# Language-model tower on one Trainium2 core: RoPE attention rebuilt beside the MoE, PSUM shared out anew, query rounds moved from VectorE to GpSimd

## Chip, cores and metric

One core of one Trainium2 chip runs the whole program in one launch. The metric is device time in microseconds (us) of that core. TensorE is called PE in the rows, VectorE DVE, ScalarE ACT, GpSimd POOL and SyncE SP; PEld is TensorE's loading of weights.

## What is computed

Sequences: 64 of T = 128 tokens with C = 64 channels. Token coordinates go through three small normed layers, then one additive attention with residual, then one transformer block:

```python
# attention of the tower: G = 2 groups of 32 channels
attn = einsum('bqkgd,d->bqkg', relu(Qg - Kg), w_mlp) + b_mlp[0]
attn = softmax(relu(attn), axis=2)
h = h + einsum('bqkg,bkdg->bqdg', attn, Vg)
# block: h + ffn(layernorm(h)); in the ffn, 4 query heads, 2 key heads, 16 channels each
q = q * cos + rotate_half(q) * sin          # and k alike
x = x + softmax(causal(q k^T / 4)) v @ wo.T
probs = softmax(rmsnorm(x) @ router.T)      # 8 experts, 2 taken
out = sum_e weights[e] * (silu(f @ w1[e].T) * (f @ w3[e].T)) @ w2[e].T
```

`relu(q - k)` is the dear part: 128 x 128 x 64 differences for each sequence, which no matrix product gives.

## The kernel before

The 64 sequences are 32 pairs, and two pairs ("a" and "b") make one of 16 groups. A pair's additive attention holds the channels of its two sequences on the 128 partitions. Its queries go by in eight **query rounds**: each builds a 128 x 2048 piece of max(q, k) or relu(q - k) in `ring` (four slots per round) and TensorE sums it over the channels with the signs of `w_mlp` into one PSUM bank per pair. `ROUNDS` says who builds a round: "v" is one VectorE instruction over 2048 columns (`mx`, L1049), "g" sixteen GpSimd instructions over 128 (`pm`, L836), "a" sixteen ScalarE ones (`rl`, L733). The v and g rounds are read by TensorE as two fp16 halves (L509), the a rounds as fp32 (L516), always with 32 output columns per matmul, four of them side by side. `front_norm`, `front_mm` and `front_split` (L477 to L484, L712 to L723, L1036, L1040) make q, k and v of a pair, in a PSUM bank `pA` of its own; `soft_*` and `pair_add` (L739 to L750, L524, L529, L1057 to L1069) end it.

The block then takes a group of four sequences (names `f_*`). `f_tr`, `f_v` transpose and make values; `f_q`, `f_k` (L470) make q, its rotated twin, k and its twin with eight fp32 matmuls of 256 columns over all 128 rows, half of whose weights are zero; VectorE multiplies by cosine and sine (L1008, L1009) and adds (L1098, L1106), GpSimd adds the last two heads of k (L869). `f_sc` (L560, L562), `f_max`, `f_exp`, `f_turn` (L567, L767), `f_val` (L572) and `f_weigh` are attention for four sequences, each in a bank of `pF`. `f_yt`, `f_wo` end it. `f_xs` splits the normed input into fp16 high and low parts, 64 rows each. In `f_h` an expert step n of 11 multiplies them by w1 and w3, each in a high and a low part: four fp16 matmuls of 512 columns (L607, L608, L611, L612), then ScalarE's silu (L792) and VectorE's product (L1151). `f_e` (L620, L1156) multiplies by w2, `f_s` (L877 to L885) sums the experts, `top2` weights them.

`ORDER` holds for each engine a written list of these steps for one turn of a loop over groups; "f_h.3-1" is step 3 of the group before, "rnd.0:a+1" the first round of pair a of the next group. The engines run their lists in order and meet at semaphores only. The first row of TensorE's list, GpSimd's first row, and two waits inside `f_h`:

```python
"f_v-1 f_q-1 f_k-1 rnd.4:a rnd.5:a rnd.6:a rnd.7:a rnd.8:a rnd.0:b rnd.1:b front_mm:a+1 f_sc.0-1 "
"f_ke-1 pm.0:b f_norm-1 pm.1:b pm.2:b pm.3:b front_stat:b+1 f_rms-1 pm.0:a+1 front_stat:a+2 pm.1:a+1 "
nth(pe, "f_sg", g, NT, n - 1)
nth(pe, "f_hh", g, NT, n - 1)
```

By the waits w1's matmuls for step n want the silu of step n-2 done, w3's the product of n-2, since the steps take two pairs of banks in turn.

## Time and profile before

| what | value |
|---|---|
| median of 3 runs | 1165.87 us (1164.37 to 1168.31) |
| profiled execution | 1170.24 us, its span 1168.5 us |
| mean granted TensorE clock | 0.885 of full speed |
| busy: PE, DVE, POOL, ACT | 969.9, 923.8, 758.9, 716.0 us |

How to read the rows: times are us unless marked ns; "x8" counts instructions; what stands after "|" or in brackets is idle time of the engine just before and who ended it. An fp32 matmul shows as two MATMUL instructions. A matmul's length includes its way through the array, so the next one of a stream starts before the last has ended.

### The profile page before, as it was taken

The page shows a single profiled execution, that of the slowest core. Times are in us where ns is not written, and L with a number is a line of the kernel's source. Part 1 is how long each engine was busy: PE and PEld are TensorE (multiplying, and loading weights), DVE is VectorE, ACT ScalarE, POOL GpSimd, SP SyncE. Part 2 cuts the span into 40 slices and gives each one's busy share as a digit, 9 for nine tenths or more (in the row PEclk, how much of TensorE's full clock was granted, in tenths as well). Part 3 has the DMA queues.
Part 4 walks back from the last instruction along what each step waited for, and adds up shares of the span by engine and source line. Part 5 has one row for each costly group of instructions (what it writes and reads, how often), then busy time and mean ns, then how long its engine had stood idle before and what let it go on. Part 6 is the DMA issues. An engine that isn't in the chain of part 4 may idle for free.

```text
span 1168.5 us, 21469 instructions
## 1 busy us (share of the span) xinstructions
PE 969.9 (83%) x6714; PEld 613.2 (52%) x6714; DVE 923.8 (79%) x1917; ACT 716.0 (61%) x2117; POOL 758.9 (65%) x932
## 2 busy tenths in 40 slices
PE   4456988888898888889898888998888988898867
PEld 3313636565655636465554636565554636565634
DVE  5878787878879787978879797888879787876644
ACT  3356775848385775848476775748486774846332
POOL 5488847668584957667484857668494847756221
PEclk9756789898979999897989999798989989897969
DMA  3200000000000000000000000000000000000000
GB/s 124 64 25 6 3 8 4 10 3 11 2 11 2 2 11 2 9 2 11 2 7 7 2 11 2 9 2 11 2 5 8 2 9 1 10 1 10 5 1 6
DMA packets 22714, 12.43 MB, mean 11 GB/s; under 512 B 9704, under 2 KB 22272, under 8 KB 22424
## 3 DMA queue, kind: packets, MB, share of 16 engines
q1 hardware_dynamic: 22680, 12.01, 3.6%
q8 instruction: 17, 0.28, 0.1%
q14 instruction: 17, 0.14, 0.0%
HBM read 7.81 MB, written 4.19 MB: 10 GB/s over the span
## 4 chain that ended last, share of the span: by engine, by line
PE 43%; DVE 24%; ACT 18%; issue 11%; POOL 3%; DMA 0%; DVEq 0%; ACTq 0%; SPq 0%; POOLq 0%
DVE ring L1049 8%; PE pT L509 6%; PE pF L620 5%; PE pF L470 5%; PE pT L516 5%; PE pF L572 5%; ACT ring L733 5%; DVE hh L1151 4%; PE pF L560 3%; ACT fp L762 3%; ACT sg L792 3%; PE pT L529 2%; PE pF L584 2%; POOL ring L836 2%; ACT L792 2%
## 5 line engine op out<-in xcount | busy, mean ns | idle before, releaser
L836 POOL TENSOR_SCALAR ring<-pk 128x128 f32<-128x128 f32 x512 | 411.9, 820 | 9.6 <-PE pT L509 4.0
L1049 DVE TENSOR_TENSOR ring<-pk 128x2048 f32<-128x2048 f32 x160 | 369.5, 2321 | 7.8 <-ACT pk L723 6.7
L733 ACT ACTIVATE ring<-qk 128x128 f32<-128x128 f32 x1024 | 320.1, 408 | 55.6 <-PE pT L516 55.6
L620 PE MATMUL pF<-W,hh 128*128 128x128 f32 x1408 | 168.9, 278 | 22.9 <-DVE oe L1156 12.3
L620 PEld LDWEIGHTS pF<-W,hh 128*128 128x128 f32 x1408 | 160.5, 192 | 32.2 <-DVE oe L1156 18.7
L792 ACT ACTIVATE sg<-pF 128x512 f32<-128x512 f32 x176 | 103.4, 596 | 61.2 <-PE pF L612 58.7
L509 PE MATMUL pT<-ring,sg 128*32 128x512 f16 x1536 | 126.7, 454 | 10.0 <-DVE ring L1049 5.9
L1151 DVE TENSOR_TENSOR hh<-sg,pF 128x512 f32<-128x512 f32 x176 | 117.0, 683 | 19.2 <-ACT sg L792 18.9
L877 POOL TENSOR_TENSOR o<-oe 128x512 f32<-128x512 f32 x32 | 68.2, 2132 | 88.3 <-DVE oe L1156 88.3
L753 ACT ACTIVATE fxT<-pF 128x256 f32<-128x256 f32 x16 | 6.1, 384 | 181.2 <-PE pF L536 181.2
L572 PE MATMUL pF<-vf,r 128*128 128x17 f32 x512 | 85.2, 307 | 12.2 <-ACT r L767 12.1
L572 PEld LDWEIGHTS pF<-vf,r 128*128 128x128 f32 x512 | 80.4, 243 | 23.9 <-ACT r L767 23.9
L560 PE MATMUL pF<-ke,qe 128*128 128x512 f32 x128 | 69.1, 622 | 28.1 <-issue 20.5
L607 PE MATMUL pF<-xsT,w1h 128*128 128x512 f16 x176 | 69.9, 397 | 26.7 <-ACT sg L792 26.7
L762 ACT ACTIVATE fp<-pF,fnm 128x128 f32<-128x128 f32 x256 | 72.3, 396 | 26.5 <-DVE fnm L1113 25.0
L509 PEld LDWEIGHTS pT<-ring,sg 128*32 128x32 f16 x1536 | 41.0, 106 | 87.5 <-issue 50.7
L611 PE MATMUL pF<-xsT,w3h 128*128 128x512 f16 x176 | 69.9, 397 | 17.1 <-DVE hh L1151 12.2
L847 POOL TENSOR_TENSOR frr<-fu,half 128x4 f32<-128x4 f32 x16 | 18.3, 1141 | 94.2 <-DVE fu L1085 94.2
L516 PE MATMUL pT<-ring,sg 128*32 128x512 f32 x512 | 77.6, 682 | 0.0
L608 PE MATMUL pF<-xsT,w1l 128*128 128x512 f16 x176 | 69.6, 396 | 0.0
L1110 DVE TENSOR_REDUCE fmx<-pF 128x4 f32<-128x512 f32 x64 | 44.3, 691 | 32.0 <-PE pF L562 31.8
L612 PE MATMUL pF<-xsT,w3l 128*128 128x512 f16 x176 | 68.2, 388 | 0.0
(187 smaller groups left out, 1724.5 us busy)
## 6 DMA issues: line engine op xcount, KB each, us to landing
h_scratch<-ring SPq DMA_DIRECT2D x8, 256.0 KB, 2.5
hin<-h_scratch SPq DMA_DIRECT2D x32, 64.0 KB, 1.8
...
```

Of the source, the lines that this page charges most:

```text
L509: last = nc.tensor.matmul(bank(s)[32 * j:32 * j + 32, :], sg16[:, 32 * r:32 * r + 32], halves(ring[:, 4 * r + j, :])[:, :, part_of], start ...
L516: last = nc.tensor.matmul(bank(s)[32 * j:32 * j + 32, :], sg32[:, 32 * r:32 * r + 32], ring[:, 4 * r + j, :], start=False, stop=n == NR - ...
L560: nc.tensor.matmul(pF[n][:], qe[:, n, :], ke[:, n, :, :].rearrange("p h t -> p (h t)"), start=True, stop=False)
L572: last = nc.tensor.matmul(pF[n][:, KW * h:KW * h + KW], fpT[n][:, h, :], vf[:, n, h * NKV // NH, :], start=True, stop=True)
L607: nc.tensor.matmul(one[:], w1h[:, n, :], xsT[:], start=True, stop=False)
L620: last = nc.tensor.matmul(pF[n % 2][:, C * e0:C * e0 + 2 * C], hh[:, t, 128 * n:128 * n + 128], w("w2")[:, P * t:P * t + P], start=t == 0, ...
L733: ins = nc.scalar.activation(ring[:, 4 * r + j, T * i:T * i + T], qk[s][:, T:2 * T], ACT.Relu, bias=qk[s][:, q:q + 1], scale=-1.0)
L762: last = nc.scalar.activation(fp[n][:, h, :], pF[n][:, T * h:T * h + T], ACT.Exp, bias=fnm[n][:, h:h + 1], scale=HD ** -0.5)
L792: nc.scalar.activation(sg[n % 2][:], pF[2 * (n % 2)][:], ACT.Silu).then_inc(S["f_sg"], 1)
L836: ins = nc.gpsimd.tensor_scalar(ring[:, 4 * r + j, T * i:T * i + T], pk[s][:, T:2 * T], ABOVE, pk[s][:, q:q + 1], ALU.min, ALU.max)
L1049: nc.vector.tensor_tensor(ring[:, 4 * r:4 * r + 4, :].rearrange("p j (i t) -> p j i t", i=4), pk[s][:, 0:T].rearrange("p (i j v) -> p v j ...
L1151: nc.vector.tensor_tensor(hh[:, n, :], sg[n % 2][:], pF[2 * (n % 2) + 1][:], ALU.mult).then_inc(S["f_hh"], 1)
```

## The change

- Rounds: per pair three on VectorE, three on GpSimd, two on ScalarE; GpSimd's share grows from one to three. The order in which TensorE takes them (`ISSUE`) changes.
- Keys in PSUM: `front_key` copies the 128 x 128 keys of a pair into a PSUM bank `pK`, and `mx` reads its keys there; its other operand stays in SBUF. GpSimd still reads `pk`.
- PSUM: `pT` now also takes `front_*` of a pair (from the third pair on) before that pair's rounds; `pY` is two banks for all of RoPE attention, `pH` three banks for the MoE. Attention of two sequences at a time.
- RoPE: weights and twin lie in the two halves of each head's 32 rows, so `f_qk` has four matmuls of 256 columns over 64 rows each; VectorE multiplies once for q (`csq`) and once for k (`cs`); one matmul `f_kk` adds and spreads k, and ScalarE copies it out (`f_ke`). The add of q falls into the score matmul.
- Values: `f_val` puts weights of 32 columns and moves the transposed scores, 32 matmuls of 128 columns in place of 16 of 17; the sums come out spread over the head's rows, so `f_weigh` takes a reciprocal of 128 x 128, and `f_yt` goes. `f_max` writes the negated maximum at once.
- MoE: inputs and weights stay fp32; w1 lies on rows 0 to 63 and w3 on rows 64 to 127, and a step is two fp32 matmuls of 512 columns. With three banks step n waits for the silu of step n-1 and the product of n-2. `f_xs` becomes eight fp32 matmuls, `f_route` four. The top-2 chain has 17 links, dealt out singly over VectorE's list.
- `ORDER` is new for every engine and spans up to three groups behind ("f_h.8-2"); the MoE steps and the attention matmuls stand between rounds.
- Prologue: GpSimd no longer splits w1 and w3; eight small loads of cosine and sine and four of `wo` are added on SP's queue, and VectorE waits for the former before its first norm. The weights w1, w3 come in two loads.

```diff
-ROUNDS = "vvvvvgaa"
+ROUNDS = "vvvgggaa"
...
-ISSUE = [0, 1, 2, 6, 3, 4, 5, 7]
+ISSUE = [0,3,6,1,4,2,7,5]
...
-            sp.dma_start(w13raw[:, 0:2 * NT * P], w13).then_inc(S["ld_w13"], 16)
+            for b in range(2):
+                rows = slice(C * b, C * b + C)
+                sp.dma_start(wh[rows, :], w13[rows, NT * P * b:NT * P * b + NT * P]).then_inc(S["ld_w13"], 16)
+            for h in range(NH):
+                for i, name in enumerate(("cos", "sin")):
+                    sp.dma_start(cs[HP * h + HD * i:HP * h + HD * i + HD, :],
+                                 kf[HP * h:HP * h + HD, KCOL[name][0]:KCOL[name][1]]).then_inc(S["ld_cs"], 16)
+            sp.wait_ge(S["w_wo"], 1)
+            for h in range(NH):
+                sp.dma_start(wo32[HP * h:HP * h + HD, :],
+                             wts[HD * h:HD * h + HD, WCOL["wo"][0]:WCOL["wo"][0] + C]).then_inc(S["ld_wo"], 16)
...
-                elif part == "f_q":
-                    project(0, pF[3])
+                elif part == "f_qk":
                     pe.wait_ge(S["f_va"], g + 1)
-                    project(1, pF[2]).then_inc(S["f_q"], 1)
-                elif part == "f_k":
-                    before(pe, "f_oe", g, 4)
-                    project(2, pF[0])
-                    project(3, pF[1]).then_inc(S["f_k"], 1)
+                    before(pe, "f_res", g, 1)
+                    for m in range(2):
+                        for b in range(2):
+                            rows = slice(C * b, C * b + C)
+                            last = nc.tensor.matmul(half_y(b)[:, 256 * m:256 * m + 256], ropew[rows, 2 * m, b, :],
+                                                    fxT[rows, :, :], start=True, stop=True)
+                    last.then_inc(S["f_proj"], 1)
+                elif part == "f_kk":
+                    pe.wait_ge(S["f_qe"], g + 1)
+                    pe.wait_ge(S["f_rk"], g + 1)
+                    nc.tensor.matmul(half_y(0), twin[:], rk[:].rearrange("p n t -> p (n t)"),
...
-                        pe.wait_ge(S["f_kep"], g + 1)
-                        pe.wait_ge(S["f_krope"], g + 1)
-                    nc.tensor.matmul(pF[n][:], qe[:, n, :], ke[:, n, :, :].rearrange("p h t -> p (h t)"),
+                    elif n >= 2:
+                        nth(pe, "f_y", g, 4, n - 1)
+                    nc.tensor.matmul(heads(n), qe[:, n, :], ke[:, n, :, :].rearrange("p h t -> p (h t)"),
                                      start=True, stop=False)
-                    nc.tensor.matmul(pF[n][:], identb[:], maskb[:].unsqueeze(1).to_broadcast([P, NH, T]),
...
-                        last = nc.tensor.matmul(pF[n][:, KW * h:KW * h + KW], fpT[n][:, h, :],
-                                                vf[:, n, h * NKV // NH, :], start=True, stop=True)
+                    for at in range(2):
+                        for h in range(NH):
+                            values = ones32[:, 0:HP] if at else vf[:, n, h * NKV // NH, :]
+                            last = nc.tensor.matmul(heads(n)[HP * h:HP * h + HP, T * at:T * at + T], values,
+                                                    fpT[n % 2][:, h, :], start=True, stop=True, skip_group_check=True)
                     last.then_inc(S["f_pv"], 1)
...
-                elif part == "f_wo":
-                    pe.wait_ge(S["f_yT"], g + 1)
-                    for i in range(2):
-                        last = nc.tensor.matmul(pF[0][:, 256 + 128 * i:384 + 128 * i], yT[:, i, :], w("wo"),
+                    for n in range(4):
+                        last = nc.tensor.matmul(half_y(1)[:, C * n:C * n + C], yT[:, n, :], wo32[:],
                                                 start=True, stop=True)
                     last.then_inc(S["f_wo"], 1)
...
+                    if not (isinstance(g, int) and g == 0):
+                        pe.wait_ge(S["f_oe"], g * 4 - 2)
                     for b in range(4):
-                        last = nc.tensor.transpose(pF[1][:].bitcast(F16)[:, 128 * b:128 * b + 128],
-                                                   xs[:, b, :, :].rearrange("p a c -> p (a c)"), hc("ident"))
+                        for rows in (slice(0, C), slice(C, P)):
+                            last = nc.tensor.matmul(pH[0][rows, 128 * b:128 * b + 128], x2[:, b, :], k("ident"),
...
-                    one, three = pF[2 * (n % 2)], pF[2 * (n % 2) + 1]
+                    if n == 0:
+                        pe.wait_ge(S["f_xsT"], g + 1)
+                        before(pe, "f_oe", g, 4)
+                    else:
+                        nth(pe, "f_sg", g, NT, n)
                     if n == 1:
                         pe.wait_ge(S["f_la"], g + 1)
                     if n >= 2:
-                        nth(pe, "f_sg", g, NT, n - 1)
-                    nc.tensor.matmul(one[:], w1h[:, n, :], xsT[:], start=True, stop=False)
-                    nc.tensor.matmul(one[:], w1l[:, n, :], xsT[:], start=False, stop=True)
-                    if n >= 2:
                         nth(pe, "f_hh", g, NT, n - 1)
-                    nc.tensor.matmul(three[:], w3h[:, n, :], xsT[:], start=True, stop=False)
-                    nc.tensor.matmul(three[:], w3l[:, n, :], xsT[:], start=False, stop=True).then_inc(S["f_h13"], 1)
+                    nc.tensor.matmul(one(n)[:], wh[0:C, P * n:P * n + P], xsT[0:C, :], start=True, stop=True)
+                    nc.tensor.matmul(three(n)[:], wh[C:P, P * n:P * n + P], xsT[C:P, :],
+                                     start=True, stop=True).then_inc(S["f_h13"], 1)
...
                         nth(pe, "f_hh", g, NT, NT)
-                    elif n >= 2:
-                        nth(pe, "f_oe", g, 4, n - 1)
...
+                elif part == "f_ke":
+                    act.wait_ge(S["f_kk"], g + 1)
+                    for h in range(NH):
+                        rows = slice(HP * h, HP * h + HP)
+                        last = nc.scalar.activation(ke[rows, :, h, :], half_y(0)[rows, :].rearrange(
+                            "p (n t) -> p n t", n=4), ACT.Copy)
+                    last.then_inc(S["f_ke"], 1)
...
+                elif part == "front_key":
+                    dve.wait_ge(S["a_hi"], p + 1)
+                    dve.wait_ge(S["a_lo"], p + 1)
+                    nc.vector.tensor_copy(keys(s), pk[s][:, T:2 * T]).then_inc(S["a_key"], 1)
...
-                        dve.wait_ge(S["a_hi"], p + 1)
-                        dve.wait_ge(S["a_lo"], p + 1)
+                        dve.wait_ge(S["a_key"], p + 1)
...
+                        keys(s).unsqueeze(1).unsqueeze(1).to_broadcast([P, 4, 4, T]),
                         ALU.max).then_inc(S["i_mx"], 1)
...
-                elif part == "f_rotq":
-                    dve.wait_ge(S["f_q"], g + 1)
-                    rotate(pF[3], pF[2], r1, r2).then_inc(S["f_qrope"], 1)
                 elif part == "f_qe":
-                    dve.wait_ge(S["f_qrope"], g + 1)
-                    nc.vector.tensor_tensor(qe[:], r1[:], r2[:], ALU.add).then_inc(S["f_qe"], 1)
-                elif part == "f_rotk":
-                    dve.wait_ge(S["f_k"], g + 1)
-                    rotate(pF[0], pF[1], r3, r4).then_inc(S["f_krope"], 1)
-                elif part == "f_ke":
-                    dve.wait_ge(S["f_krope"], g + 1)
-                    for h in range(2):
-                        rows = slice(HP * h, HP * h + HP)
-                        last = nc.vector.tensor_tensor(ke[rows, :, h, :], r3[rows], r4[rows], ALU.add)
-                    last.then_inc(S["f_ke"], 1)
+                    dve.wait_ge(S["f_proj"], g + 1)
+                    rotate(qe, 0, csq).then_inc(S["f_qe"], 1)
+                elif part == "f_rk":
+                    dve.wait_ge(S["f_proj"], g + 1)
+                    rotate(rk, 1, cs).then_inc(S["f_rk"], 1)
...
-                    pv = pF[n][:, 0:NH * KW].rearrange("p (h v) -> p h v", v=KW)
-                    nc.vector.reciprocal(frd[n][:], pv[:, :, HD]).then_inc(S["f_rd"], 1)
+                    nc.vector.reciprocal(frd[n % 2][:], heads(n)[:, T:2 * T]).then_inc(S["f_rd"], 1)
                     nth(dve, "f_rd", g, 4, n + 1)
-                    nc.vector.tensor_tensor(y[:, n, :].rearrange("p (h d) -> p h d", h=NH), pv[:, :, 0:HD],
-                                            frd[n][:].unsqueeze(2).to_broadcast([P, NH, HD]),
+                    nc.vector.tensor_tensor(yT[:, n, :], heads(n)[:, 0:T], frd[n % 2][:],
                                             ALU.mult).then_inc(S["f_y"], 1)
```

**TensorE in the MoE steps, inside the loop.** Before (`pF` with its number is the bank; L607 and L608 are w1, L611 and L612 w3):

```order
L611 MATMUL pF3<-xsT,w3h 128x512
L612 MATMUL pF3<-xsT,w3l 128x512
...
L607 MATMUL pF0<-xsT,w1h 128x512
L608 MATMUL pF0<-xsT,w1l 128x512
L611 MATMUL pF1<-xsT,w3h 128x512
L612 MATMUL pF1<-xsT,w3l 128x512
...
L607 MATMUL pF2<-xsT,w1h 128x512
L608 MATMUL pF2<-xsT,w1l 128x512
```

After (L639 is w1, L640 w3; L534 and L541 are rounds, L520 opens a pair, L590 and L592 are scores):

```order
L534 MATMUL pT<-ring,sg16 32x512 x8
...
L639 MATMUL pH2<-xsT,wh 128x512
L640 MATMUL pH0<-xsT,wh 128x512
...
L541 MATMUL pT<-ring,sg32 32x512 x4
...
L534 MATMUL pT<-ring,sg16 32x512 x8
L520 MATMUL pT<-pk1,nk16 32x512 x8
...
L639 MATMUL pH1<-xsT,wh 128x512
L640 MATMUL pH2<-xsT,wh 128x512
L590 MATMUL pY<-ke,qe 128x512
L592 MATMUL pY<-maskb,identb 128x512
L590 MATMUL pY<-ke,qe 128x512
L592 MATMUL pY<-maskb,identb 128x512
```

Eight of the eleven steps stood one behind another; now each has a round or attention work before the next.

**GpSimd, inside the loop, from a pair's first GpSimd round.** Before:

```order
L833 TENSOR_TENSOR pause_p<-half 128x1
L836 TENSOR_SCALAR ring<-pk 128x128 x4
...
L842 TENSOR_TENSOR ve<-mv,K 128x2
L844 TENSOR_TENSOR rstd<-ve,half 128x2
L836 TENSOR_SCALAR ring<-pk 128x128 x4
L847 TENSOR_TENSOR frr<-fu,half 128x4
L836 TENSOR_SCALAR ring<-pk 128x128 x8
```

After:

```order
L865 TENSOR_TENSOR pause_p<-half 128x1
L868 TENSOR_SCALAR ring<-pk 128x128 x16
...
L865 TENSOR_TENSOR pause_p<-half 128x1
L868 TENSOR_SCALAR ring<-pk 128x128 x16
...
L865 TENSOR_TENSOR pause_p<-half 128x1
L868 TENSOR_SCALAR ring<-pk 128x128 x8
...
L898 TENSOR_TENSOR o<-oe 128x512
...
L899 TENSOR_TENSOR o<-o 128x256
...
L900 TENSOR_TENSOR o<-o 128x128
...
L906 TENSOR_TENSOR fo<-res,o 128x128
L868 TENSOR_SCALAR ring<-pk 128x128 x4
L879 TENSOR_TENSOR frr<-fu,half 128x4
```

Sixteen instructions of L836 make one round; where a pair had one such row-set it now has three (x16, x16 and 8 + 4 + 4), with the sums of the experts between them.

## Rows read from the trace of the kernel before

**Rows 1.** Busy time (count) by engine, clock, DMA share, GB/s, of one stretch.

```profile
282.10:876.00 593.90, 519.65 (x3734) 329.16 (x3730) 494.73 (x1037) 391.12 (x1171) 408.26 (x513) 0.91 0.02 6
```

**Rows 2.** Waits of TensorE in that stretch: us in total, times, longest.

```profile
PE pF L607 <- ACT sg L792: 16.5, 9, 1.8
...
PE pF L620 <- DVE oe L1156: 7.7, 9, 0.9
...
PE pF L572 <- ACT r L767: 7.2, 15, 0.6
```

**Rows 3.** TensorE in order of time, in the MoE loop (start, length).

```profile
424.42 0.39 PE L607 MATMUL pF<-xsT,w1h 128*128 128x512 f16 x1 [1.83 <-ACT sg L792]
...
432.35 0.38 PE L607 MATMUL pF<-xsT,w1h 128*128 128x512 f16 x1
...
433.22 0.38 PE L607 MATMUL pF<-xsT,w1h 128*128 128x512 f16 x1
...
435.51 1.10 PE L509 MATMUL pT<-ring,sg 128*32 128x512 f16 x16
```

**Rows 4.** TensorE in order of time, round a router step.

```profile
418.90 0.17 PE L598 MATMUL pF<-wrl,xsT 128*128 128x8 f16 x1
419.00 0.64 PE L509 MATMUL pT<-ring,sg 128*32 128x512 f16 x8
```

**Rows 5.** TensorE in order of time, RoPE attention.

```profile
450.07 3.67 PE L470 MATMUL pF<-fxT,W 128*128 128x256 f32 x16
453.67 1.06 PE L516 MATMUL pT<-ring,sg 128*32 128x512 f32 x8
454.56 1.54 PE L509 MATMUL pT<-ring,sg 128*32 128x512 f16 x24
...
461.32 1.02 PE L560 MATMUL pF<-ke,qe 128*128 128x512 f32 x2
462.18 0.38 PE L562 MATMUL pF<-maskb,identb 128*128 128x512 bf16 x1
...
466.44 1.07 PE L572 MATMUL pF<-vf,r 128*128 128x17 f32 x8 [0.41 <-ACT r L767]
```

**Rows 6.** VectorE by line, 282.1 to 876.0 us: busy, mean ns | idle before.

```profile
L1049 DVE TENSOR_TENSOR ring<-pk 128x2048 f32<-128x2048 f32 x90 | 208.1, 2320 | 4.2 <-ACT pk L723 4.0
...
L1106 DVE TENSOR_TENSOR ke<-r 32x512 f32<-32x512 f32 x18 | 12.9, 717 | 0.1
L1008 DVE TENSOR_TENSOR r<-pF,K 128x512 f32<-128x512 f32 x18 | 12.5, 692 | 25.9 <-PE pF L470 25.9
...
L1117 DVE RECIPROCAL frd<-pF 128x4 f32<-128x4 f32 x36 | 6.2, 172 | 0.9 <-PE pF L572 0.9
```

**Rows 7.** GpSimd in order of time, two stretches.

```profile
165.60 1.42 POOL L836 TENSOR_SCALAR ring<-pk 128x128 f32<-128x128 f32 x4
...
464.44 12.51 POOL L836 TENSOR_SCALAR ring<-pk 128x128 f32<-128x128 f32 x12
```

**Rows 8.** VectorE in order of time, the same two stretches.

```profile
166.13 0.69 DVE L1151 TENSOR_TENSOR hh<-sg,pF 128x512 f32<-128x512 f32 x1 [0.49 <-ACT sg L792]
...
465.58 4.64 DVE L1049 TENSOR_TENSOR ring<-pk 128x2048 f32<-128x2048 f32 x2
```

**Rows 9.** ScalarE by line, 282.1 to 876.0 us.

```profile
L767 ACT ACTIVATE r<-pF 128x512 f32<-128x512 f32 x36 | 23.0, 676 | 0.3
...
L792 ACT ACT_TABLE_LOAD x9 | 11.5, 1283 | 0.2
```

**Rows 10.** VectorE reciprocals of the prologue, by form, 11 to 62 us.

```profile
L982 DVE RECIPROCAL prs<-psd 128x8 f32<-128x8 f32 x8 | 1.5, 189 | 0.0
...
L982 DVE RECIPROCAL prs<-psd 128x32 f32<-128x32 f32 x2 | 0.7, 348 | 1.1 <-ACT psd L655 1.1
```

**Rows 11.** VectorE in order of time: the first and the last group enter the FFN.

```profile
113.38 1.43 DVE L1090 TENSOR_SCALAR fxr<-h,fmv,frr 128x64 f32<-128x64 f32 x4 [0.91 <-POOL frr L847]
...
1096.41 0.98 DVE L1090 TENSOR_SCALAR fxr<-h,fmv,frr 128x64 f32<-128x64 f32 x4
```

More of the change, by code:

```diff
@@ L241, in tower @@
         pT = ps("pT", [P, 1024])
-        pA = ps("pA", [P, 512])
-        pQ = ps("pQ", [P, 512])
-        pF = [ps(f"pF{s}", [P, 512]) for s in range(4)]
+        pK = ps("pK", [P, 512])
+        pY = ps("pY", [P, 1024])
+        pH = [ps(f"pH{s}", [P, 512]) for s in range(3)]
         arena = ring[:, :, :].rearrange("p a b -> p (a b)")
@@ L323, in bank, with front, half_y, heads @@
             return pT[:, 512 * s:512 * s + 512]
+        def front(p, s):
+            return half_y(p) if isinstance(p, int) and p < 2 else bank(s)
+        def half_y(n):
+            return pY[:, 512 * n:512 * n + 512]
+        def heads(n):
+            return half_y((n + 1) % 2)
+        def keys(s):
+            return pK[:, T * s:T * s + T]
+        def one(n):
+            return pH[(1 + 2 * n) % 3]
+        def three(n):
+            return pH[(2 + 2 * n) % 3]
+        def mixed(n):
+            return pH[(2 * NT + 1 + n) % 3]
         def halves(x):
```

307 lines of the change are left out of this document (143 added, 164 removed), and 40 rows, old and new, of the table ORDER.

## Prediction

> **What bounds the kernel now.** I read first the busy time by stretch, then TensorE's waits, then the order of time inside one group. The stretch from 282.1 to 876.0 us holds nine groups [rows 1], so a group costs 593.9 / 9 = 66.0 us. In it TensorE is busy 519.7 / 9 = 57.7 us, VectorE 55.0, GpSimd 45.4 and ScalarE 43.5. TensorE and VectorE together set the pace, and each waits for the other: TensorE stands idle 66.0 - 57.7 = 8.3 us per group. The waits name the places [rows 2]: w1's matmuls of a MoE step wait for silu (16.5 / 9 = 1.8 us), the w2 stage for VectorE's emptying of its bank (7.7 / 9 = 0.9), the value matmuls for the copy of the turned scores (7.2 / 9 = 0.8). In the MoE loop nine steps and the value matmuls of a pair take 435.51 - 424.42 = 11.1 us, while one step of a stream takes 433.22 - 432.35 = 0.87 [rows 3]; 9 x 0.87 is 7.8, so some 2.5 us go to the chain TensorE, ScalarE, VectorE, and part of that hides in "busy", because a matmul's length includes its way through the array.
>
> Outside the repeating part, the first group enters the FFN at 113.4 us and the last at 1096.4 [rows 11]: (1096.4 - 113.4) / 15 = 65.5 us per group, and 72.1 us of tail to the end of the span, 1168.5.
>
> **The change on VectorE, per group.** Rounds: ten of 2.32 us [rows 6] become six. The second operand is in PSUM; the product of silu, also one operand in each memory, takes 0.69 us for 512 columns [rows 8], a quarter of a round's columns, so I keep the price: 4 x 2.3 = -9.2. Key copies: two of 128 x 128, between the 0.17 us of a 4-column and the 0.69 of a 512-column instruction [rows 6, 8]; I take 0.25, +0.5. RoPE: four multiplications like L1008 at 0.69 and the add of q, alike in size, and the two additions of k at 0.72 [rows 6] are 4.9 us; two multiplications remain, 1.4: -3.5. Reciprocals: 128 columns instead of 4. From 8 to 32 columns the time rises from 0.189 to 0.348 us [rows 10], 0.0066 per column, so 128 give 0.348 + 96 x 0.0066 = 0.98; four make 3.9 for 4 x 0.17 [rows 6]: +3.2. Its bounds are 0.35 and 1.3 each. Smaller edits (no second scaling after the maximum, no fp16 split of the input, a shorter top-2 chain) take about 2 us away. Sum: 55.0 - 9.2 + 0.5 - 3.5 + 3.2 - 2.0 = **44 us**.
>
> **On GpSimd.** Its 128-column instruction has two prices. Four take 1.42 us (0.36 each) where VectorE runs only the silu product beside them [rows 7, 8]; twelve take 12.5 us where VectorE runs its rounds, two of which (4.64 us) stand as one block from 465.58. A GpSimd instruction beside a round lasts as long as the round. With keys in PSUM I expect the first price: 96 x 0.36 = 34.6 us for the rounds, instead of 25 us for 32. The rest of its work is 45.4 - 25 = 20.4; the add of k (some 3 us) goes, and the sums of the experts and the pauses lose their blocked time (some 4): **48 us**.
>
> **On ScalarE.** `f_ke` adds four copies of 512 columns at up to 0.68 [rows 9], but streams overlap: +2.4. The order puts Exp work twice among the silus, so four table loads per group instead of two (nine of L792 in nine groups [rows 9], and L745 has as many), 1.28 each: +2.6. Minus one copy (0.4): **48 us**.
>
> **On TensorE.** MoE step: a 512-column fp32 matmul takes 462.18 - 461.32 = 0.86 us [rows 5]. If w1 on rows 0 to 63 and w3 on rows 64 to 127 run side by side, a step costs 0.86 for today's 0.87; if not, 1.72. The nearest row is that of the fp32 rounds: eight instructions, four matmuls side by side in the columns, take 454.56 - 453.67 = 0.89, that is one matmul's time. Rows instead of columns are no row of this trace, so 0.86 and 1.72 are both ends, and I take 0.86: 0. Values: eight instructions take 1.07 us, of which 0.17 is the way through that an 8-column matmul shows [rows 4, 5], so four sequences are 3.6. The new ones are 64 instructions of 128 columns; at a quarter of a 512-column one, 0.43 / 4 = 0.11, they are 7 us one by one and 1.8 four side by side; I take 2, by the fp32 rounds: -1.6. Projections: 453.67 - 450.07 = 3.6 us for sixteen instructions [rows 5]; eight over half the rows are 0.9 to 1.8: -2.3. `f_kk`: +0.9. Router and input transposes in fp32: 8 instructions, and 16 two side by side, at 0.11 are 1.8, against some 0.6 now: +1.2. No `f_yt`: -0.5. Then the changes of shape: the first 32-column matmul starts 0.10 us after an 8-column one [rows 4]. The loop had 10 changes between 128-column, 32-column and half-row matmuls, the new list has 33: +23 x 0.1 = +2.3. It speaks against the change, and the Trainium skill (TensorEngine Tiling, Key Properties) says so too: a change of tiling mode drains the engine. With the rule the sum stands as it is; without it, at no cost per change, the whole would be 2.3 x 15 = 35 us shorter. Sum on TensorE: -1.6 - 2.3 + 0.9 + 1.2 - 0.5 + 2.3 = 0: **57.7 us**, unchanged.
>
> So TensorE alone sets the pace, and the gain is in its idle time. The three others are at 44 to 48 us, ten below it. I expect the MoE steps, now with a round between each two, to give back 2.5 us, the w2 stage with its third bank and the value waits 1 each: -4.5 of 8.3, which leaves **61.5 us** per group, 4.5 less than 66.0 in the repeating part and 4.0 less than the 65.5 between the FFN entries; I take 4.2 x 15 = **-63 us**.
>
> **The ends.** Up to 113.4 us the rounds of the first group are VectorE's; four fewer are 9.2 us, and I take -8 (bounds 0 and -12). VectorE now waits for small loads before its first norm, which no row prices: 0 to 5, I take +3. The tail: the last group's scores, MoE steps and w2 stage fall into two further turns, beside the group before, while only 72.1 us stand there now: +5 to +15, I take +6. Sum: -63 - 8 + 3 + 6 = -62. The profiled execution took 1170.2 us, so 1108.2; the median is 4.4 below that execution: **1104 us**.
>
> **Rivals.**
> 1. *The two halves of a MoE step don't overlap fully* (slower). Each step then costs up to 0.86 more, 11 steps x 15 groups x 0.86 = +142: 1246 us. It decides from 62 / 165 = 0.38 us per step. For it: no row shows row halves side by side. Against: columns do it without loss. Half an overlap (+0.43) gives +71, 1175. The Trainium skill (TensorE: Matmul & The Clock Gate, Measured speedup vs the span model) gives four row tiles 3.07 times the speed of one; by that ratio an estimate for the step is 0.86 / 0.77 = 1.12 and the total about 1147, still faster. No run here shows it yet. Chance 0.11.
> 2. *Waits only move.* Three banks make step n wait for silu n-1 (before: n-2), attention has two banks where it had four, and `front_*` waits until its bank's pair is added. If TensorE's idle time stays 8.3, the group costs 66: 1104 + 63 = 1167; with half of it, 1135. For it: silu takes its turn behind rounds on ScalarE. Chance 0.17, between 1135 and 1190.
> 3. *GpSimd stays blocked* although keys are in PSUM, since `mx` still reads queries from SBUF. Then 6 x 2.3 = 13.8 us come onto 48, 62, and with some waits 66 to 67 per group: 1104 + 5 x 15 = about 1180. Against: [rows 7, 8], where the silu product blocks nothing. Chance 0.04.
> 4. *The waits nearly go.* Idle 3 to 4 us and a clock nearer full than 0.91 [rows 1]: 57 us per group, 1104 - 4.5 x 15 = 1036. Chance 0.17.
>
> The forecast has 0.51. A measurement of this kernel tells a change from none at about 0.3%, 3.5 us. Faster: 0.51 + 0.17 + half of rival 2 (0.09) = 0.77; same 0.05 (rivals 2 and 3); slower 0.11 + 0.04 + 0.03 = 0.18. The range 1040 to 1180 leaves out half of rival 4 and rival 1's full price, about 0.2.
>
> **What would show it.** In the profile after: group spacing near 61.5; TensorE busy over 90% there, VectorE about 44 us, GpSimd and ScalarE 48 per group; a mean of 0.36 to 0.4 us for the GpSimd instruction, 2.3 for the round on VectorE; w1's and w3's matmuls of a step starting together, a step in 0.86; four table loads per group; reciprocals near 1 us. Wrong would be: w3's start 0.4 or 0.86 after w1's (rival 1); a GpSimd mean over 0.7 (rival 3); TensorE idle over 7 us per group, behind silu or the copies (rival 2).

## The result, and the profile after

| what | before | after |
|---|---|---|
| median | 1165.12 us (4 runs) | 1033.30 us (4 runs, 1032.21 to 1039.00) |
| ratio, 95% interval | | 0.887 (0.884 to 0.891) |
| profiled execution | 1170.24 | 1032.33, its span 1030.5 us |
| first group enters the FFN | 113.4 | 113.1 |
| last group enters the FFN | 1096.4 | 916.4 |
| from there to the end of the span | 72.1 | 114.1 |

The change takes 11.3% away; -62 us was forecast, -132 came, and 1033.3 lies below the range. From one FFN entry to the next the kernel takes (916.4 - 113.1) / 15 = 53.6 us for 65.5: -179.7 in all. The start gives -0.3, the tail +42.0. The sum, -138.0, is the difference of the two profiled executions (-137.9).

Busy time by stretch, ten groups in the middle of the kernel after (columns as in [rows 1]):

```profile
321.90:863.80 541.90, 524.48 (x4543) 302.79 (x4542) 448.16 (x981) 477.20 (x1352) 477.07 (x1218) 1.00 0.03 7
```

A group takes 54.2 us. TensorE is busy 52.4 of them, VectorE 44.8, ScalarE 47.7, GpSimd 47.7. So TensorE is at work 97% of the time, and its clock is 1.00 where [rows 1] have 0.91. Its waits in that stretch (us in total, times, longest), but for one of 0.2 us:

```profile
PE pY L577 <- DVE res L1139: 7.8, 10, 0.8
PE pH L639 <- ACT sg L824: 5.9, 10, 0.6
```

The clock row of the page after, 40 slices of 25.8 us:

```profile
PEclk9856688999999999999999999999999999998856
```

From the 8th slice to the 36th none is lower than 9, and in steps of 12 us each reads 1.00 from 168 to 910 us. Before, no group was free of half clock (1.2 GHz). Three groups of the kernel before, after which the pattern repeats:

```profile
441.70:506.40 64.70, 55.78 (x417) 35.06 (x416) 54.79 (x116) 43.31 (x130) 45.44 (x58) 0.95 0.02 6
506.40:573.90 67.50, 60.34 (x416) 37.94 (x415) 55.15 (x115) 43.73 (x130) 44.97 (x58) 0.87 0.02 6
573.90:639.70 65.80, 57.15 (x417) 36.70 (x416) 54.94 (x117) 43.31 (x130) 45.63 (x58) 0.92 0.02 6
```

The same instructions cost TensorE 55.8 busy us at a mean clock of 0.95 and 60.3 at 0.87. A clock c over a stretch s means 2 x (1 - c) x s at half clock: 6.5, 17.6 and 10.5 us, 11.5 per group.

Groups of instructions by line, the same ten groups after (they answer to [rows 6, 7, 9, 10]):

```profile
L1072 DVE TENSOR_TENSOR ring<-pk,pK 128x2048 f32<-128x2048 f32 x60 | 136.6, 2277 | 0.0
...
L1128 DVE RECIPROCAL frd<-pY 128x128 f32<-128x128 f32 x40 | 38.1, 952 | 3.8 <-PE pY L604 3.8
...
L1064 DVE COPY pK<-pk 128x128 f32<-128x128 f32 x20 | 5.6, 282 | 0.0
...
L824 ACT ACT_TABLE_LOAD x20 | 25.7, 1283 | 0.4
...
L818 ACT ACT_TABLE_LOAD x10 | 12.8, 1283 | 0.2
L800 ACT ACT_TABLE_LOAD x10 | 12.8, 1283 | 0.2
...
L868 POOL TENSOR_SCALAR ring<-pk 128x128 f32<-128x128 f32 x962 | 341.1, 373 | 4.0 <-ACT pk L754 4.0
```

Rounds on VectorE 2.28 us (2.3 predicted), reciprocals 0.95 (0.98), copies 0.28 (0.25), four table loads per group as predicted, GpSimd's instruction 0.373 (0.36).

TensorE in order of time, one MoE step after (L639 is w1, L640 w3, L502 the next pair's transpose):

```profile
406.23 0.69 PE L639 MATMUL pH<-xsT,wh 64*128 64x512 f32 x1
406.24 0.69 PE L640 MATMUL pH<-xsT,wh 64*128 64x512 f32 x1
406.76 0.59 PE L639 MATMUL pH<-xsT,wh 64*128 64x512 f32 x1
406.77 0.59 PE L640 MATMUL pH<-xsT,wh 64*128 64x512 f32 x1
407.29 0.33 PE L502 MATMUL pT<-K,xn 128*128 128x128 f32 x1
```

w1 and w3 start within 0.01 us of each other. From the step's start to the next instruction it is 1.06 us: 0.53 for the first pass of the fp32 matmul, and 0.53 from the second to the next instruction, which is 0.43 for the pass and 0.10 for the change of shape. That a pass itself takes 0.43 shows where one step follows another; these rows are from the kernel of run 8 (L647 there is w1):

```profile
938.10 0.59 PE L647 MATMUL pH<-xsT,wh 64*128 64x512 f32 x1
...
938.53 0.59 PE L647 MATMUL pT<-xsT,wh 64*128 64x512 f32 x1
...
938.96 0.59 PE L647 MATMUL pT<-xsT,wh 64*128 64x512 f32 x1
```

### The profile page after: what moved, and what is told of

Its sections match the earlier page's. It is cut to its first block, busy times and chain, and to the rows that moved or that the text cites. A ratio compares the mean times of both kernels' runs of the same rounds, so it can differ in the third digit from the quotient of the medians.

```text
span 1030.5 us, 23627 instructions
## 1 busy us (share of the span) xinstructions
PE 906.9 (88%) x7354; PEld 523.2 (51%) x7354; DVE 756.3 (73%) x1649; ACT 784.9 (76%) x2197; POOL 777.2 (75%) x1945
## 4 chain that ended last, share of the span: by engine, by line
PE 50%; POOL 27%; ACT 9%; issue 6%; DVE 5%; DMA 1%; SPq 1%; POOLq 0%; ACTq 0%; DVEq 0%
POOL ring L868 16%; PE pH L639 16%; PE pT L534 6%; PE pY L590 4%; PE pH L649 3%; POOL o L898 3%; PE pT L541 3%; ACT ring L764 2%; PE pT L554 2%; POOL o L899 2%; ACT L824 2%; PE pY L597 2%; PE pH L619 2%; PE pY L577 2%; ACT sg L824 2%
## 5 line engine op out<-in xcount | busy, mean ns | idle before, releaser
L868 POOL TENSOR_SCALAR ring<-pk 128x128 f32<-128x128 f32 x1536 | 542.9, 372 | 15.1 <-ACT pk L754 13.0
L639 PE MATMUL pH<-xsT,wh 64*128 64x512 f32 x352 | 209.7, 677 | 24.8 <-ACT sg L824 20.1
L1072 DVE TENSOR_TENSOR ring<-pk,pK 128x2048 f32<-128x2048 f32 x96 | 218.4, 2278 | 0.5 <-DMA h_scratch<-ring 0.4
L640 PE MATMUL pH<-xsT,wh 64*128 64x512 f32 x352 | 209.9, 678 | 0.0
L1156 DVE TENSOR_TENSOR hh<-sg,pH 128x512 f32<-128x512 f32 x176 | 118.8, 682 | 70.5 <-ACT sg L824 69.0
L649 PE MATMUL pH<-W,hh 128*128 128x128 f32 x1408 | 169.1, 279 | 1.4 <-DVE hh L1156 1.4
L649 PEld LDWEIGHTS pH<-W,hh 128*128 128x128 f32 x1408 | 165.7, 195 | 8.7 <-issue 4.3
L824 ACT ACTIVATE sg<-pH 128x512 f32<-128x512 f32 x176 | 104.9, 596 | 70.7 <-PE pH L640 68.0
L534 PE MATMUL pT<-ring,sg 128*32 128x512 f16 x1536 | 120.7, 406 | 12.4 <-POOL ring L868 12.1
L639 PEld LDWEIGHTS pH<-xsT,wh 64*128 64x128 f32 x352 | 54.5, 194 | 116.6 <-ACT sg L824 78.5
L534 PEld LDWEIGHTS pT<-ring,sg 128*32 128x32 f16 x1536 | 28.9, 96 | 100.7 <-issue 61.2
L590 PE MATMUL pY<-ke,qe 128*128 128x512 f32 x128 | 70.6, 634 | 2.5 <-DVE yT L1130 2.0
L800 ACT ACTIVATE fp<-pY,fnm 128x128 f32<-128x128 f32 x256 | 70.5, 371 | 2.0 <-DVE fnm L1124 1.8
L541 PE MATMUL pT<-ring,sg 128*32 128x512 f32 x512 | 69.7, 619 | 1.8 <-ACT ring L764 1.8
L640 PEld LDWEIGHTS pH<-xsT,wh 64*128 64x128 f32 x352 | 54.5, 193 | 0.0
## 6 DMA issues: line engine op xcount, KB each, us to landing
W<-wts SPq DMA_DIRECT2D x1, 1508.0 KB, 10.6
wh<-w SPq DMA_DIRECT2D x2, 352.0 KB, 10.1
```

The costliest lines, as they stand in the source:

```text
L534: last = nc.tensor.matmul(bank(s)[32 * j:32 * j + 32, :], sg16[:, 32 * r:32 * r + 32], halves(ring[:, 4 * r + j, :])[:, :, part_of], start ...
L541: last = nc.tensor.matmul(bank(s)[32 * j:32 * j + 32, :], sg32[:, 32 * r:32 * r + 32], ring[:, 4 * r + j, :], start=False, stop=n == NR - ...
L590: nc.tensor.matmul(heads(n), qe[:, n, :], ke[:, n, :, :].rearrange("p h t -> p (h t)"), start=True, stop=False)
L639: nc.tensor.matmul(one(n)[:], wh[0:C, P * n:P * n + P], xsT[0:C, :], start=True, stop=True)
L640: nc.tensor.matmul(three(n)[:], wh[C:P, P * n:P * n + P], xsT[C:P, :], start=True, stop=True).then_inc(S["f_h13"], 1)
L649: last = nc.tensor.matmul(mixed(n)[:, C * e0:C * e0 + 2 * C], hh[:, t, 128 * n:128 * n + 128], w("w2")[:, P * t:P * t + P], start=t == 0, ...
```

## The experiments

Times are medians; the kernel before, run along with them, took 1165.75 to 1166.64. Unless a heading says otherwise, the edit is made to the changed kernel (1033.3). Of a long list only the changed stretch is printed.

**1. Keys in SBUF again.**

```diff
-                        keys(s).unsqueeze(1).unsqueeze(1).to_broadcast([P, 4, 4, T]),
+                        pk[s][:, T:2 * T].unsqueeze(1).unsqueeze(1).to_broadcast([P, 4, 4, T]),
```

> The changed kernel, but VectorE's rounds read their keys from SBUF again (the copy into PSUM stays). Theory A (TensorE is the pace maker at 54.2 us per group, and the half-clock stretches of before came with its idle time): each of the six rounds now holds one GpSimd instruction for 2.3 us in place of 0.37, +11.6 us on 47.7, so GpSimd sets 60 to 62 us per group; TensorE idles 7 us or more, half-clock stretches come back (granted clock 0.90 to 0.97 in the steady part) and its busy time rises from 52.4 to 54 or more; 1033 + 15 x 6.5 = about 1130 us. Rival B (the busy time fell only because the change took work away from TensorE): same pace by GpSimd, but TensorE busy stays 52.4 and the clock 1.00. Rival C (GpSimd was never held up by this): 1033 us.

1193.5 us, ratio 1.023 (1.020 to 1.026): slower than the kernel before. Two groups:

```profile
440.90:502.90 62.00, 52.85 (x454) 30.36 (x454) 45.23 (x99) 47.94 (x137) 60.70 (x123) 1.00 0.03 6
502.90:567.70 64.80, 57.20 (x454) 32.00 (x454) 45.76 (x99) 48.12 (x137) 60.35 (x123) 0.92 0.02 6
```

GpSimd's rounds over seven groups:

```profile
L868 POOL TENSOR_SCALAR ring<-pk 128x128 f32<-128x128 f32 x673 | 327.7, 504 | 0.0
```

Its mean instruction takes 504 ns for 373, it is busy 60.5 us per group (47.7 + 11.6 had been reckoned) and sets the pace. TensorE's busy time is 52.9 in the group at full clock and 57.2 in the one at 0.92, so rival B falls: its busy time hangs on the clock, not only on what the change took away. The half clock comes back with the idle time, as theory A says, though not in every group: the first one above idles 9.2 us and reads 1.00. The total is some 60 us above what I expected, since the steady group takes 64.8 us, 10.6 more and not 6.5.

**2. The halves of a MoE step one after the other.** This kernel leaves out the product with w3 and takes w1 twice.

```diff
-                    nc.tensor.matmul(three(n)[:], wh[C:P, P * n:P * n + P], xsT[C:P, :],
+                    nc.tensor.matmul(three(n)[:], wh[0:C, P * n:P * n + P], xsT[0:C, :],
```

> The changed kernel, but the second matmul of a MoE step takes its weights and inputs from rows 0 to 63 like the first (it multiplies by w1 again in place of w3), so the two can't lie side by side. Theory A (TensorE sets the pace, row halves overlap): a step goes from 1.06 us to about 1.75, +0.7 x 11 = +7.7 us per group, 62 us per group, with the tail +13: 1033 + 14 x 7.7 + 13 = 1154 us (1140 to 1175); clock stays 1.00 in the steady part. Rival (the halves gained nothing, or TensorE has slack): within 1% of 1033.

1233.6 us, far above the 1154 expected. The fastest of its four executions took 1202.7 us at a mean clock of 0.913, the other three 1232.9 to 1242.2 at 0.883 to 0.890; the trace is of the one with 1232.9. A step in order of time:

```profile
563.70 1.12 PE L639 MATMUL pH<-xsT,wh 64*128 64x512 f32 x2
564.66 1.02 PE L640 MATMUL pH<-xsT,wh 64*128 64x512 f32 x2
565.61 0.63 PE L534 MATMUL pT<-ring,sg 128*32 128x512 f16 x8
```

Two groups:

```profile
413.80:476.60 62.80, 61.65 (x455) 34.25 (x455) 44.54 (x99) 47.95 (x136) 47.98 (x123) 1.00 0.03 6
539.40:614.90 75.50, 74.42 (x458) 38.90 (x457) 44.63 (x99) 48.17 (x137) 47.67 (x122) 0.82 0.02 5
```

A step takes 565.61 - 563.70 = 1.91 us for 1.06, a group at full clock 62.8 for 54.2 (+8.6, foreseen +7.7). That is the price of rival 1 in full, and it shows that TensorE is the bound. What was not foreseen is the second group: TensorE idles 1.1 us in it, and yet the clock is 0.82. Read in steps of 3 us, TensorE is busy throughout from 554 us on, and the clock goes to half at about 575.5 and back at about 602. Four groups out of fifteen are like that or nearly so (67.6 to 75.5 us).

**3. Both matmuls of a step over all 128 rows**, to look at that. Each of the two then holds the sum of both products, so this kernel too leaves out part of the MoE.

```diff
-                    nc.tensor.matmul(one(n)[:], wh[0:C, P * n:P * n + P], xsT[0:C, :], start=True, stop=True)
-                    nc.tensor.matmul(three(n)[:], wh[C:P, P * n:P * n + P], xsT[C:P, :],
+                    nc.tensor.matmul(one(n)[:], wh[:, P * n:P * n + P], xsT[:, :], start=True, stop=True)
+                    nc.tensor.matmul(three(n)[:], wh[:, P * n:P * n + P], xsT[:, :],
```

> The changed kernel, but both matmuls of a MoE step run over all 128 rows (both give the sum of the w1 and the w3 product), one after the other. Meant for the half-clock stretches that the variant with both matmuls on rows 0 to 63 showed in a TensorE that idled only 1.1 us per group. Theory E (they come with how little of the array the long matmuls fill): same step of 1.8 us, steady groups of 62.5 us with clock 1.00 throughout, 1150 to 1165 us, runs close to one another. Rival (they come by chance at any full load): irregular half-clock stretches as there, 1200 us or more, runs 2 to 3% apart.

1150.4 us, ratio 0.986 (0.984 to 0.988), four runs within 3.2 us. A group:

```profile
410.30:472.30 62.00, 60.83 (x457) 34.81 (x456) 44.66 (x100) 47.93 (x137) 47.69 (x123) 1.00 0.03 6
```

A step in order of time:

```profile
434.38 1.12 PE L639 MATMUL pH<-xsT,wh 128*128 128x512 f32 x2
435.34 1.02 PE L640 MATMUL pH<-xsT,wh 128*128 128x512 f32 x2
```

The first matmul takes 0.96 us from start to start, as in run 2. The steady groups take 62.0 us at clock 1.00. So theory E stands as far as one pair of kernels can show it: with the long matmuls one after the other on half the rows the steady part fell to half clock four times in the trace, with all the rows never, and the mean clock is 0.953 in each of the four executions here, where even the fastest of run 2 has 0.913. The time is the one that theory E named (1150 to 1165).

**4. Five rounds on VectorE, one on GpSimd** (and the `mx` and `pm` entries of the lists to match).

```diff
-ROUNDS = "vvvgggaa"
+ROUNDS = "vvvvvgaa"
-ISSUE = [0,3,6,1,4,2,7,5]
+ISSUE = [0,1,6,2,3,4,7,5]
```

> The changed kernel with the old dealing of rounds: five on VectorE, one on GpSimd, two on ScalarE, orders adapted. Theory A (four rounds off VectorE are what lets TensorE run without waiting): VectorE has 44.8 + 4 x 2.28 = 53.9 us of work per group plus waits, so the group takes 57 to 60 us, TensorE idles 4 us or more and half-clock stretches return; the first group enters the FFN earlier since GpSimd no longer holds it up (105 us for 113); in all 1033 + 14 x 4 - 8 = about 1080 us (1060 to 1110). Rival (the new order alone gives the gain, VectorE's load doesn't matter): TensorE stays at 54.2 per group, 1025 to 1035 us.

1239.8 us, ratio 1.062 (1.059 to 1.066). Two groups:

```profile
441.30:507.60 66.30, 57.65 (x457) 33.00 (x456) 52.61 (x104) 47.76 (x137) 24.87 (x55) 0.92 0.02 6
507.60:578.40 70.80, 60.73 (x457) 34.30 (x456) 52.44 (x104) 47.93 (x136) 24.93 (x54) 0.88 0.02 6
```

TensorE's longest waits over three groups:

```profile
PE pT L534 <- DVE ring L1072: 21.5, 16, 2.2
```

VectorE's work is near what I reckoned (52.5 us for 53.9), but the group takes 66 to 71 and the kernel 130 us more than the range I gave: 21.5 / 3 = 7.2 us of TensorE's time per group go to waiting for a round. The first FFN entry, at 112.3, is hardly earlier than 113.1. In the order as adapted here the kernel needs VectorE with time to spare; whether another order could do with less was not tried.

**5. and 6. In the kernel before: keys in PSUM alone, then with the new dealing too** (`pQ` is a bank that is free after the prologue; the second has twelve `pm` entries per pair in place of four).

```diff
+                        nc.vector.tensor_copy(pQ[:, T * s:T * s + T], pk[s][:, T:2 * T]).then_inc(S["a_key"], 1)
...
-                        pk[s][:, T:2 * T].unsqueeze(1).unsqueeze(1).to_broadcast([P, 4, 4, T]),
+                        pQ[:, T * s:T * s + T].unsqueeze(1).unsqueeze(1).to_broadcast([P, 4, 4, T]),
...
-ROUNDS = "vvvvvgaa"
+ROUNDS = "vvvgggaa"
```

> The kernel before, with one part of the change alone: each pair's keys are copied into PSUM and VectorE's rounds read them there. Theory A: a GpSimd instruction beside a round falls from 2.3 to 0.37 us, but GpSimd (45 us of 66 per group) isn't waited for; VectorE gets 0.6 us more per group; 1160 to 1172 us, no difference. Rival (GpSimd's late sums and k additions hold up TensorE): 2 to 4 us less per group, 1110 to 1140.

1160.4 us, ratio 0.996 (0.994 to 0.999). GpSimd's instruction, nine groups:

```profile
L836 POOL TENSOR_SCALAR ring<-pk 128x128 f32<-128x128 f32 x288 | 111.8, 407 | 0.0
```

0.407 us for 0.796 before, and the groups still take 64.6, 67.6 and 65.8. What is won lies in the start: the first FFN entry is at 104.6 instead of 113.4, 8.8 of the 11.0 us between the two profiled spans (5.4 between the medians).

> The same, with the new dealing of rounds too (three VectorE, three GpSimd, two ScalarE) in the old order, layout and MoE. Theory A (freeing VectorE of four rounds is most of the gain, whatever the order): VectorE 46 us per group, TensorE's idle time halves to 4 and its half-clock time shrinks, 60 to 61 us per group, 1085 to 1100 us with a start held up by GpSimd. Rival D (the MoE steps in a block wait for silu and product all the same, and the old order keeps its waits): idle 7 us or more, 64 to 66 per group, 1145 to 1170 us.

1175.0 us, ratio 1.007 (1.005 to 1.009). Two groups:

```profile
444.90:511.30 66.40, 58.42 (x416) 36.64 (x415) 48.44 (x113) 43.55 (x130) 52.18 (x126) 0.90 0.02 6
511.30:577.80 66.50, 55.51 (x416) 35.19 (x415) 48.32 (x113) 43.67 (x130) 52.27 (x126) 0.95 0.02 6
```

VectorE has 18 us to spare per group, GpSimd 14, and nothing is won: TensorE idles 8.0 and 11.0 us. The first entry comes at 116.0, so the dealing costs the start 11.4 us. Theory A is wrong here; rival D has the mechanism right, and the time is 5 us above its range. The two groups also differ by 6.6 us at half clock and take the same time: here half clock costs busy time (58.4 us for 55.5) and no time of the kernel.

**7. Ten of the eleven MoE steps in one block** (the three lists reordered; on TensorE they now read

```diff
-"rnd.4:b+1 f_h.5-1 rnd.5:b+1 rnd.6:b+1 f_h.6-1 soft_pv:a+1 f_h.7-1 "
+"rnd.4:b+1 rnd.5:b+1 rnd.6:b+1 soft_pv:a+1 f_h.1-1 f_h.2-1 f_h.3-1 f_h.4-1 f_h.5-1 f_h.6-1 f_h.7-1 "
```

and the next turn begins with `f_h.8-2 f_h.9-2 f_h.10-2`).

> The changed kernel with ten of its eleven MoE steps standing in one block again (the lists of TensorE, ScalarE and VectorE reordered, nothing else). Theory D (the order is worth the gain: rounds and attention fill the wait for silu): in the block a step takes 1.83 us, as in the tail, for 1.06, so +0.77 x 10 = 7.7 us of idle per group, half-clock stretches return and cost 2 to 3 us more; 64 to 65 us per group, about 1033 + 15 x 10 = 1185 us (1150 to 1200). Rival (engines have slack enough, the block only moves the waits): 54 to 57 us per group, 1033 to 1075.

1237.8 us, ratio 1.064 (1.059 to 1.070). Steps in order of time:

```profile
596.06 0.69 PE L639 MATMUL pH<-xsT,wh 64*128 64x512 f32 x1 [0.69 <-ACT sg L824]
...
597.88 0.69 PE L639 MATMUL pH<-xsT,wh 64*128 64x512 f32 x1 [0.70 <-ACT sg L824]
```

Two groups:

```profile
564.10:629.10 65.00, 53.34 (x457) 30.47 (x456) 44.13 (x100) 48.20 (x136) 47.87 (x123) 1.00 0.02 6
629.10:700.30 71.20, 60.84 (x457) 32.55 (x456) 44.18 (x100) 48.20 (x136) 47.86 (x123) 0.86 0.02 6
```

The kernel takes 38 us more than the top of the range that I gave theory D. A step in the block takes 1.82 us, and the block costs 65.0 - 54.2 = 10.8 us per group at full clock. That is the price of a block with three banks, where each step waits for the silu just before it; the block of the kernel before had four, its step waited for the silu of n-2, and its waits were smaller (they are added up in the next section). So the 10.8 us are not what the order won over the kernel before. The second group also prices the clock: 2 x 0.14 x 71.2 = 19.9 us at half clock cost 6.2 us of time and 7.5 of busy time, 0.31 and 0.38 per us. In the kernel before, its groups of 64.7 and 67.5 us give 2.8 and 4.6 us for 11.1, 0.25 and 0.41 per us. Most groups here stay at 1.00 though TensorE idles 11.7 us in each; so idle time alone doesn't say when the clock falls.

**8. Four banks in the tail.**

```diff
+        def one(n, g=None):
+            return (pH[1], bank(0))[n % 2] if late(g) else pH[(1 + 2 * n) % 3]
...
+                    elif n >= 2:
+                        nth(pe, "f_sg", g, NT, n - 1)
```

(`three` alike; `late` holds for the last two groups, whose steps then wait for the silu of n-2.)

> The changed kernel, but the MoE steps of the last two groups use four PSUM banks (two of pH, two of pT, which are free by then), so a step waits for the silu of two steps ago. Theory (the tail is 41 us longer than before because a step there waits for the silu just before it, 1.8 us per step at full clock and 2.8 at half): steps of group 16 go to 1.1 to 1.5 us, 11 x 1.3 = -14, those of group 15 lie beside attention, -4; about 1015 us (1008 to 1022), steady part unchanged at 54.2. Rival (the tail hangs on the attention chain and the clock): 1030 to 1033 us.

1010.2 us, ratio 0.867 (0.863 to 0.870); once more, as the reference of 11, 1012.1 (0.865 to 0.870), as expected. The last group's steps in the kernel after (start, length):

```profile
984.71 1.22 PE L639 MATMUL pH<-xsT,wh 64*128 64x512 f32 x1 [0.69 <-ACT sg L824]
...
987.48 1.22 PE L639 MATMUL pH<-xsT,wh 64*128 64x512 f32 x1 [0.70 <-ACT sg L824]
```

Here, each row the first pass of a step:

```profile
973.48 1.06 PE L647 MATMUL pH<-xsT,wh 64*128 64x512 f32 x1
...
975.20 1.19 PE L647 MATMUL pT<-xsT,wh 64*128 64x512 f32 x1
...
976.98 0.59 PE L647 MATMUL pH<-xsT,wh 64*128 64x512 f32 x1
```

After, a step of the tail takes 2.77 us at half clock; here 1.72 to 1.78 while the clock is still half. In both kernels the clock falls while TensorE idles 4.9 us before the last group's MoE inputs. In the kernel after it stays at 0.50 from 975 us to about 1017, here it is back at 1.00 from 980 us; the 88 matmul instructions with w2 at the end take 13.0 us there and 10.1 here. The tail falls from 114.1 to 92.7 us (913.7 to 1006.4), and these 21.4 us hold both, the shorter wait and a clock that recovers. This version beats both kernels.

**9. VectorE builds six of the twelve GpSimd rounds of the first four pairs** (with the four banks).

```diff
+LENT = {0: (1, 2), 1: (1, 2), 2: (2,), 3: (2,)}
...
+                    if n // 4 in lent(p):
+                        return
```

> The changed kernel with the four banks in the tail (1010 us so far), and in the first two pairs two of the three GpSimd rounds, in the next two pairs one, built by VectorE. Theory (GpSimd, busy 46.5 of the 51 us from 62 to 113, holds up the first group): the first FFN entry comes at 100 to 104 us for 110.6, 1000 us (994 to 1004), steady part 54.2. Rival (prologue loads or ScalarE hold it up): 1007 to 1012 us.

1009.5 us, ratio 0.865 (0.862 to 0.867). The first entry comes at 108.4 for 110.6, the second takes 47.0 us for 45.4: no gain. GpSimd's full load in the start,

```profile
64.47 14.15 POOL L868 TENSOR_SCALAR ring<-pk 128x128 f32<-128x128 f32 x40 [2.12 <-DMA h_scratch<-ring]
...
79.56 13.81 POOL L868 TENSOR_SCALAR ring<-pk 128x128 f32<-128x128 f32 x40
```

(kernel after), is no longer the bound once it is halved; the chain then goes through ScalarE's rounds (67.3 to 81.6 us) and VectorE's (82.9 to 91.7).

**10. The product with wo in the free half of the keys' bank, the residual taken two steps later** (with the four banks).

```diff
-f_wo-1 front_stat:a+2 f_x2-1 front_split:b+1 mx.2:a+1
+f_wo-1 front_stat:a+2 f_x2-1 front_split:b+1 f_wr-1 mx.2:a+1
```

> The changed kernel with the four banks in the tail (1010 us), and the product with wo put into the unused half of the keys' bank; VectorE takes the residual from there two steps later, so that neither it nor the next projections wait for GpSimd's last sum. Theory: the 0.78 us per group that TensorE waits before its projections goes (54.2 to 53.4 per group), in the tail 2.5 us: 1010 - 15 x 0.8 - 2.5 = 995 us (990 to 1000). Rival (the wait moves to GpSimd's next sum or to silu): 1005 to 1012.

1012.0 us, ratio 0.870 (0.866 to 0.874): no gain. TensorE's waits over ten groups:

```profile
PE pH L623 <- DVE x L1153: 10.5, 10, 1.1
PE pH L647 <- ACT sg L832: 5.9, 10, 0.6
```

The wait for `res` (7.8) is gone, and one for `x2` (10.5) stands in its place, one step later. The rival was right.

**11. One step of TensorE's list moved** (with the four banks).

```diff
-front_norm:a+1 f_val.0-1 f_h.8-2
+front_norm:a+1 f_h.8-2
-rnd.5:b+1 rnd.6:b+1 f_h.6-1
+rnd.5:b+1 rnd.6:b+1 f_val.0 f_h.6-1
```

> The kernel with four banks in the tail (1010 us), with one step of TensorE's list moved: the value matmuls of a group's first sequence stand right behind a round, whose shape they share, before the seventh MoE step instead of between the transpose of the next pair and the ninth. That takes two changes of shape out of each group. Theory (0.10 us per change, and TensorE is the pace maker): 54.2 to 54.0 us per group, 3 us in all, 1007 us. Rival (the moved matmuls wait for the copy of their scores, or the MoE step loses the work that covered its silu): 54.4 to 55 per group, 1012 to 1020.

> The kernel with four banks in the tail once more, for the comparison with the one above on the same chip: 1010 us, 54.2 per group.

1032.8 us, ratio 0.885 (0.883 to 0.887), against 1012.1: 20 us slower. TensorE's waits over ten groups, which take 55.6 us each:

```profile
PE pH L647 <- ACT sg L832: 11.6, 20, 0.6
PE pY L608 <- ACT fpT L813: 6.6, 10, 0.7
```

Two changes of shape fewer are 0.2 us; the moved matmuls wait 0.66 us for their scores, and the MoE step that they had covered 0.57 for its silu, together most of the 1.4 us by which a group is longer. The rival again, and by more than it named (1012 to 1020 us).

## Why the prediction was wrong

**Three engines.** VectorE 44 forecast, 44.8 measured; GpSimd 48 and 47.7; ScalarE 48 and 47.7. The durations that came from [rows 6 to 10] held within 0.03 us each. Rival 3, GpSimd still blocked, was ruled out by [rows 7, 8] and fell; run 1 prices it at 160 us.

**What was missing.** A steady group became 11.8 us shorter (66.0 to 54.2) and 4.5 were forecast. Of the 7.3 us between, 5.3 are TensorE's busy time and 2.0 its idle time.

**TensorE "57.7 unchanged": the step that failed.** I added the parts to a busy time that was measured at a mean clock of 0.91, and so carried the half clock of before into a kernel that has none. By the price of run 7, 11.5 x 0.38 = 4.3 us of the 57.7 were half clock, which leaves 53.4 at full clock (53.0 by the price of the kernel before); 52.4 came. Run 1 shows it in one kernel: 52.9 or 57.2 for the same instructions. The parts themselves were near. A change of shape costs 0.09 to 0.10 as reckoned, and one thing more that I hadn't: the first pass of an fp32 matmul of 512 columns behind it takes 0.53 us and not 0.43 (+1.1 per group for eleven MoE steps). What takes some 2 us away again isn't settled. One part may be that a busy time also holds the matmuls' ways through the array (a second pass lasts 0.59 us where the next starts after 0.43), which stand out where a stream is broken off and hide where it runs on; no run separates that.

**Idle 8.3 to 3.8: too little.** It went to 1.8. More waits of TensorE in the same view of the kernel before, which [rows 2] doesn't show ("issue" is idle time in which it waited for nothing that the profile shows):

```profile
PE pF L560 <- issue: 13.1, 9, 1.5
...
PE pF L611 <- DVE hh L1151: 7.4, 15, 0.7
...
PE pF L597 <- ACT xsT L781: 5.2, 9, 0.7
PE pF L543 <- ACT fxT L753: 4.3, 9, 0.5
PE pF L584 <- ACT yT L771: 4.3, 9, 0.5
```

The MoE steps waited (16.5 + 7.4) / 9 = 2.7 us per group, near the 2.5 that I took. The waits before the scores, the router, the values and wo (L560, L597, L543, L584), 3.0 us per group, I took to stay, and they went: a TensorE that always has something ready loses nearly all of its waits, not those of the MoE alone. Taken by full clock, of the 11.8 us half clock is 11.5 x 0.31 = 3.6 (2.9 by the price of the kernel before), some 7 to 8 are idle time and some 1 is TensorE's work.

**The parts don't add up.** In the kernel before, keys in PSUM give -0.4%, and with the new dealing +0.7% (runs 5 and 6). The changed kernel short of one part is slower than the kernel before: with the old dealing +6.2%, with the keys in SBUF +2.3%, with the steps in a block +6.4% (runs 4, 1, 7). The forecast added gains; here a part pays only with the others in place, in orders that were written for the whole. What the new layout of RoPE, values and MoE gives by itself no run shows.

**The ends.** Start: -8 + 3 forecast, -0.3 measured. The +3 for the loads held: VectorE's first round starts at 64.4 us for 61.8. The -8 didn't. I counted VectorE's four rounds and read past GpSimd, whose instructions the rounds held up in the kernel before, and which after the change is on the chain from 64 to 93 us with its rounds. Keys in PSUM alone give -8.8, the dealing takes 11.4 (runs 5, 6). Tail: +6 forecast, +42.0 measured. The last two groups' MoE steps stand there without rounds between them and wait for the silu just before, 1.83 us each at full clock and 2.77 at half; I had priced a shift of turns and not what the three banks do when nothing covers the wait. Run 8 takes 21 of the 42 back with a fourth bank and the clock that comes with it. By the time at which the last group's first MoE step (L607, L639) and its w2 stage (L620, L649) start, the 42.0 lie thus: from the FFN entry to the first MoE step 61.4 us for 41.6 (+19.8), from there to w2 33.3 for 13.7 (+19.6), from there to the end of the span 19.4 for 16.7 (+2.7). So nearly half is the attention of the last group, which in the new order shares TensorE with the MoE steps of the group before.

**The rivals.** Rival 4 had the mechanism, idle nearly gone and the clock nearer full, and its 1036 us are the measured time within 3 us; I gave it 0.17. That its time is so near is luck, since its errors cancel: 54.2 per group for its 57, and a tail 36 us longer. The forecast had TensorE as the bound, and it is, but at full clock. Rival 1 is out: the pair of row halves starts within 0.01 us and takes 0.43 per pass in a row of its kind, as one matmul does. A step takes 1.06 us and 1.91 one half after the other (run 2), and 0.20 of each is the change of shape with the dearer first pass behind it; what is left is 0.86 for 1.71. The dearer first pass isn't the row halves' either: in run 3, over all 128 rows, the first matmul of a step takes 0.96 us too. The Trainium skill (TensorE: Matmul & The Clock Gate, Measured speedup vs the span model) gives 3.07 of 4 for four row tiles, from which I had estimated 1.12. The trace has no such loss for two tiles of 64 rows: 0.86 without the change of shape.
